# Windowed attention: the output projection of two token blocks at once, in every second step

**Profiler page.** The page is one execution under the profiler, slowest core; times in us unless marked ns, Lnnn a source line. Parts: engine busy times, 40 slices in busy tenths (PEclk is TensorE's granted clock), DMA queues, the critical chain, the costliest instruction groups (busy, mean ns, idle before and its releaser), DMA issues.

```text
span 4276.3 us, 184664 instructions
## 1 busy us (share of the span) xinstructions
PE 3854.5 (90%) x69664; PEld 2915.8 (68%) x69664; DVE 2784.7 (65%) x5516; ACT 2818.1 (66%) x10635; POOL 2166.5 (51%) x2032
## 2 busy tenths in 40 slices
PE   8999967999878999879998889998789998799988
PEld 5777735888537888447886368884478874588863
DVE  4444335888547888457886368884478874588853
ACT  4555525888437888247886268884378882588852
POOL 1000036677435776346776157773457753567720
PEclk8999978999889999889999889998899999899998
DMA  1000023455214555034553035551245540355520
GB/s 36 0 0 0 0 75 84 125 129 129 73 44 107 128 128 125 26 84 117 128 128 104 23 98 128 128 128 56 60 108 128 128 110 26 82 124 128 128 77 20
DMA packets 209997, 368.43 MB, mean 86 GB/s; under 512 B 23922, under 2 KB 83571, under 8 KB 207251
## 3 DMA queue, kind: packets, MB, share of 16 engines
q1 hardware_dynamic: 209812, 365.98, 33.3%
HBM read 235.74 MB, written 104.99 MB: 80 GB/s over the span
## 4 chain that ended last, share of the span: by engine, by line
PE 81%; issue 6%; DVE 4%; ACT 3%; DMA 2%; POOL 2%; SPq 1%; DVEq 0%; POOLq 0%; ACTq 0%
PE tr L1150 16%; PE po L1246 8%; PE pj L1131 7%; PE po L1223 7%; PE sc L1205 6%; PE pj L1133 6%; PE pj L1132 6%; PE po L1291 3%; PE sc L1064 3%; PE sc L1200 2%; PE tr L1047 2%; PE po L1102 1%; DMA xs_lo<-XL 1%; ACT t L565 1%; PE pj L1279 1%
## 5 line engine op out<-in xcount | busy, mean ns | idle before, releaser
L471 POOL TENSOR_TENSOR t<-t,rn 128x512 f32<-128x512 f32 x768 | 794.4, 1045 | 636.3 <-ACT rn L654 620.8
L464 POOL TENSOR_TENSOR t<-t 128x512 f32<-128x512 f32 x768 | 987.9, 1286 | 237.3 <-DVE t L865 236.7
L665 ACT ACTIVATE pr<-sc,nbias 128x64 f32<-128x64 f32 x3072 | 944.7, 342 | 168.4 <-DVE nbias L872 167.8
L665 ACT ACTIVATION_READ_ACCUMULATOR pr<-sc,nbias 128x1 f32 x3072 | 716.5, 233 | 0.0
L863 DVE TENSOR_TENSOR t<-pj,tab 128x512 f32<-128x512 f32 x768 | 526.9, 686 | 247.2 <-ACT sq L612 234.9
L1131 PE MATMUL pj<-w_hi,xs_hi 128*128 128x512 f32 x1152 | 571.0, 496 | 125.7 <-DMA xs_lo<-XL 97.3
L612 ACT ACTIVATE sq<-pj 128x512 f32<-128x512 f32 x768 | 483.2, 629 | 140.8 <-PE pj L1133 137.3
L847 DVE TENSOR_REDUCE ss<-sq 128x8 f32<-128x512 f32 x768 | 520.0, 678 | 45.0 <-ACT sq L612 44.8
L1132 PE MATMUL pj<-w_lo,xs_hi 128*128 128x512 f32 x1152 | 467.6, 406 | 7.2 <-issue 7.2
L1133 PE MATMUL pj<-w_hi,xs_lo 128*128 128x512 f32 x1152 | 469.6, 408 | 0.0
L1150 PE MATMUL tr<-ident,t 128*128 128x128 f32 x3072 | 452.7, 281 | 14.9 <-POOL t L471 13.4
(11 more groups left out here) (145 smaller groups left out, 6872.8 us busy)
## 6 DMA issues: line engine op xcount, KB each, us to landing
vW<-v_rows SPq DMA_DIRECT2D x384, 512.0 KB
v_rows<-vN SPq DMA_DIRECT2D x192, 512.0 KB, 2.6
tab<-in_tab SPq DMA_DIRECT2D x6, 2048.0 KB, 11.1
xs_hi<-N SPq DMA_DIRECT2D x384, 32.0 KB, 5.0
xs_lo<-XL SPq DMA_DIRECT2D x384, 32.0 KB, 4.6
X<-in_wqkv SPq DMA_DIRECT2D x6, 1536.0 KB, 7.4
wo<-in_wo SPq DMA_DIRECT2D x6, 512.0 KB, 3.7
X<-in_x SPq DMA_DIRECT2D x2, 1024.0 KB, 6.0
```

The source lines that it names most:

```text
L464: pool.tensor_tensor(t1[:, n, :], t1[:, n, :], t2[:, n % 2, :], ALU.add).then_inc(added, 1)
L471: pool.tensor_tensor(each, each, rn[:, n, :].unsqueeze(2).broadcast_to([P, 8, DH]), ALU.mult).then_inc(rotated, 1)
L665: last = act.activation(pr[:, p, a, :], sc[a][:, KEYS * p:KEYS * p + KEYS], ACT.Exp, bias=nbias[:, u:u + 1], accum_out=rsum[:, u:u + 1])
```

**Timings so far.**

- time, median of 3: 4292.26 us (4285.04 to 4301.16)
- profiled execution, time / span: 4278.1 us / 4276.3 us
- mean granted TensorE clock: 0.934 of full speed
- TensorE matmuls busy: 3854.5 us (90%)
- TensorE weight loads busy: 2915.8 us (68%)
- VectorE busy: 2784.7 us (65%)
- ScalarE busy: 2818.1 us (66%)
- GpSimd busy: 2166.5 us (51%)
- output projection, matmuls: 385.7 us in 3072 passes

**Reference program.**

```python
def attn_layer(x, Wqkv, qs, ksc, Wo):
    qkv = x @ Wqkv                       # 128 -> 3 x 1024
    q, k, v = jnp.split(qkv, 3, -1)
    q, k, v = (sh(q), sh(k), sh(v))      # 16 heads of 64
    q = l2norm(q) * qs
    k = l2norm(k) * ksc
    ...
    q = q * cos * scale + rotate_half(q) * sin * scale
    k = k * cos * inv + rotate_half(k) * sin * inv
    out = local_attention(q, k, v)       # windows of 32 queries, 64 keys, softmax
    out = out.transpose(0, 2, 1, 3).reshape(b, n, INNER)
    return out @ Wo                      # 1024 -> 128
for i in range(DEPTH):                   # DEPTH = 6
    x = attn_layer(shift_tokens(x), Wqkv[i], q_scale[i], k_scale[i], Wo[i]) + x
    x = ffn_layer(shift_tokens(x), ln_g[i], ln_b[i], W1[i], b1[i], W2[i], b2[i]) + x
```

**Change tried.** In steps of even parity the output projection is done for blocks s-4 and s-3 together, with 256 columns in a matmul, and so is the addition to Y; steps of odd parity have neither. The tile oT becomes twice as large, one half for each of the two blocks. The semaphores count pairs, and the odd steps no longer wait for y_done before the head outputs.

```diff
-        oT = sb("oT", [P, PAIRS, BLK])
+        oT = sb("oT", [P, PAIRS, 2, BLK])
...
                 def turned_o(a):
 
-                    if since >= 4:
-                        act.wait_ge(y_ready, g - 3)
+                    if since >= 5 and par == 1:
+                        act.wait_ge(y_ready, (g - 3) // 2)
                     act.wait_ge(oT_ready, 2 * g + a - 5)
-                    act.copy(oT[:, 4 * a:4 * a + 4, :],
+                    act.copy(oT[:, 4 * a:4 * a + 4, 1 - par, :],
                              tr_bank["o", a][:, :].rearrange("p (a n) -> p a n", n=BLK)).then_inc(oT_copied, 1)
...
-                if tail:
-                    at = block_col(s - 3)
-
-                    dve.wait_ge(y_ready, g - 2)
-                    dve.tensor_tensor(Y[:, bass.ds(at, BLK)], po[0][:, 0:BLK], Y[:, bass.ds(at, BLK)],
+                if tail and par == 0:
+                    at = block_col(s - 4)
+
+                    dve.wait_ge(y_ready, (g - 2) // 2)
+                    dve.tensor_tensor(Y[:, bass.ds(at, 2 * BLK)], po[0][:, 0:2 * BLK], Y[:, bass.ds(at, 2 * BLK)],
                                       ALU.add).then_inc(y_done, 1)
...
-                    if tail:
-                        pe.wait_ge(y_done, g - 2)
+                    if tail and par == 0:
+                        pe.wait_ge(y_done, (g - 2) // 2)
...
-                if tail:
+                if tail and par == 0:
 
                     pe.wait_ge(oT_copied, 2 * g - 4)
                     for p in range(PAIRS):
-                        last = pe.matmul(po[0][:, 0:BLK], wo[:, p, :], oT[:, p, :], start=(p == 0),
+                        last = pe.matmul(po[0][:, 0:2 * BLK], wo[:, p, :],
+                                         oT[:, p, :, :].rearrange("p b n -> p (b n)"), start=(p == 0),
                                          stop=(p == PAIRS - 1))
                     last.then_inc(y_ready, 1)
```

More of the change, by code:

```diff
@@ L156, in program @@
         a_pT = vW[:, 1, :, :].rearrange("p a (b n) -> p (a b) n", n=BLK)
-        a_qk = oT[:, :, :].rearrange("p a n -> p (a n)")[:, 0:2 * (BLK + 192)].rearrange("p (b n) -> p b n", b=2)
+        a_qk = oT[:, :, :, :].rearrange("p a b n -> p (a b n)")[:, 0:2 * (BLK + 192)].rearrange("p (b n) -> p b n", b=2)
         a_v = room[:, 3, 0:512].rearrange("p (b w n) -> p b w n", b=2, w=2)
```

**Effect.** New time over old: 1.0332, so slower.

The changed kernel took 4429.11 us (median of 4 runs, 4422.59 to 4462.0) against 4293.43 us for the kernel before on the same chip (4285.04 to 4301.16). The ratio is 1.0332, with a 95% interval of 1.0277 to 1.0386: the change costs 136 us. The prediction was 4432 us, within 4385 to 4462.

A forecast was written before the change was run, and what follows sets the result against it. TensorE bounds the 13.3 us step, ScalarE's chain 0.2 us below. Pairs grow from 26.66 to 28.25 us, 96 x 1.6 = 154 us, trimmed to 140 for shorter streams and earlier copies: 4432 us, 8 in 10 between 4385 and 4462.

The forecast's parts named there:

- no work is taken off TensorE: Output projection on TensorE: sixteen 128-column passes, 1.79 us a step, become sixteen wider ones, about 3.58 us every second step.
- the doubled projection: Sixteen 256-column passes on TensorE in every second step: 0.22 to 0.23 us each, 3.4 to 3.7 us together.
- the light step: Step without output projection: 1.79 us less on TensorE, but ScalarE's chain holds it at about 13.15 us.
- one wait of 1.6 us for the copy of kW: In the step without projection, TensorE waits some 1.6 us for ScalarE's second copy of kW.
- TensorE sets the pace: Steady step before the change: TensorE has no gap, 13.36 of 13.36 us busy, so it bounds the step.
- ScalarE's ring 0.2 us below: Chain from ScalarE's exponentials through the second copy of kW, transposes, mask and scores: period about 13.15 us, 0.2 below the step.
- the long step: Step with the output projection for two blocks: 13.33 + 1.79 = 15.1 us, bound by TensorE.
- the sum as 96 equal pairs: Whole kernel: 1.6 us more in each of 16 pairs of steps in 6 layers, 96 x 1.6 = 154 us.

**Why the prediction was right, and which of its steps were not.**

**The main cause.** The change moves TensorE's work for the output projection from every step into every second one. The step that has it twice is bound by TensorE and grew from 13.3 to 14.80 us. The step that lost it is held by a ring: TensorE's work from the scores to the next step's first q, k, v projection, then ScalarE's in-order list of squares, exponentials and copies, then the transposes and the next scores. It shrank only to 13.21 us. A pair of steps went from 26.6 to 28.01 us. It is the unevenness and not the wide form: with the same 256-column matmuls, but half the head pairs in each step, the kernel took 4298.34 us, 1.0025 times the kernel before, where the change gave 1.0332. This makes up about 107 of the 152 us between the two profiled spans (136 us between the medians); another 34 us lie at the ends of the six stages.

**Right: no work is taken off TensorE.** The forecast for the doubled projection was 3.4 to 3.7 us. It takes 3.46 us of the path, 0.216 us a pass, where sixteen passes of 128 columns took 1.79, 0.112 each. So a pair of steps is spared 0.12 us, and the halved number of weight loads buys nothing else. The Trainium skill ("TensorE: Matmul & The Clock Gate", section "Wait — 56ns, not 53.3ns?") gives a warm bf16 matmul N / 2.4 GHz and about 2.5 ns from start to start; an estimate from that page is 56 ns for 128 columns and 109 ns for 256, and the float32 passes here take twice these, 112 and 216 ns.

**Right: the light step gives almost nothing back.** The forecast was that it would stay at about 13.15 us; it is 13.21. The cause was right too: with two of ScalarE's four last exponentials left out in the light steps, the changed kernel fell from 4429.11 to 4390.79 us and its light step from 13.21 to 12.67 us, while the same cut in the kernel before did nothing (4286.69 against 4286.06 us). It was not one wait of 1.6 us for the copy of kW, though: the trace of the light step shows TensorE waiting 0.27 and 0.25 us for VectorE and then 0.25 us for that copy, with the rest hidden under the recorded durations.

**Wrong: "TensorE sets the pace", with ScalarE's ring 0.2 us below.** TensorE's gapless row was read as the limit. With seven of the eight projection matmuls left out, 1.57 us of TensorE's work in every step, a step still took 13.27 us, so the ring is as long as the step of 13.3 us. It is TensorE's own list that lies below, by the 0.15 us for which it waited for ScalarE's copy of kW in each step. The two limits are that close, and either cut alone left the pair of steps at 26.6 us; only the cut in the projection and the cut of two exponentials together shortened it, to 26.15 us. The ring was also drawn wrongly. It was said to start at ScalarE's exponentials after the scores; the chain of waits of the relieved kernel runs over TensorE from the scores up to the next step's first projection, and only from there over ScalarE's squares, exponentials and copies. Its period was put at 13.15 us and is 13.27. (The copy's end at 1012.46 and the pieces behind it, 0.50, 0.43 and 1.51 us, make 1014.90 and not 1014.95, so by its own rows the period would have been 13.11 us.) The light step's length came out right because the two readings differ by only a tenth of a microsecond.

A row of matmuls without a gap did not mean that TensorE's work was the limit. A pass is recorded as 275 ns and the next one starts 112 ns after it, so waits of up to 0.16 us leave no gap between the recorded durations. The Trainium skill says so of a neighbouring question: "Perfetto Trace Analysis", in its opening note, calls matmul busy time a bad metric of how close a kernel is to its roofline, because matmuls are pipelined. The trace agrees: with 1.57 us of matmuls taken out of a step, the busy row fell by only 0.7 us (13.3 to 12.62), and the weight loads by 1.7 (11.3 to 9.59).

**Mis-sized: the long step.** It was priced at 13.33 + 1.79 = 15.1 us and is 14.80. The doubled projection adds 3.46 - 1.79 = 1.67, and the transposes of pr, which waited about 0.15 us for the copy of kW before, no longer do (0.87 us for the eight, against 1.00 to 1.03).

**Wrong: the sum as 96 equal pairs.** The forecast multiplied 1.6 us by 16 pairs in each layer. A stage has fewer steady pairs, since its first steps take 14 to 22 us each anyway and its last two are nearly empty. From the first to the last scores a stage grew by 17.9 us, not 26; at 28.01 - 26.6 = 1.4 us a pair that is the worth of some 13 pairs. What filled the gap to the measured 136 us was a cost that the prediction did not have.

**Missing: the end of the stage.** The last step is short of work for all engines, so the doubled projection lies bare on the path there. And the step before it has no projection at all now, so TensorE is idle more, and the granted clock of the stretch from the last scores to the layer norm was 0.61 of full speed against 0.79 in the first layer. The two levels are 1.2 and 2.4 GHz, so this is some 24 us of 30.49 at the lower one, against some 10 of 23.85. In the first layer the doubled projection took 5.83 us there against 3.62 in a steady step, and the last projection matmul of a stage starts 5.7 us later than before, in a mean of six. With only the last two steps put back to single projections the kernel took 4408.64 us (1.0295 of the kernel before, 1.0254 to 1.0335, an interval that overlaps the changed kernel's), and this start came 4.4 us earlier. That the lower clock follows from the emptier step, and is not chance, is argued and not shown. By the Trainium skill ("TensorE: Matmul & The Clock Gate", section "What's actually happening") the throttled level is the default and activity releases it; the trace agrees, since the stretch in which TensorE is idle for longer (11.95 us against 7.54, 3.06 of it in one piece in the step that lost its projection) has the lower clock.

So the total came out within 3 us by luck, because two errors offset each other: too much for the steady pairs (140 us forecast, 107 found) and nothing for the ends of the stages (34 us found).

**What to carry to other kernels.**

In a software pipeline whose engines are tied within each step, batching an operation into every second step pays only if the other engines can run ahead: otherwise the pair costs the longer step of the one kind and the other limit of the other. To get the wider form without that, split the batched work by another axis, so that each step keeps its share (here half the head pairs in each step; it lost only 0.25%, and gained nothing either, as TensorE's work was not what held the step). And look at the steps that drain the pipeline, where nothing hides the doubled piece.
An engine without a gap is a candidate for the limit and not proof of it. Waits shorter than what pipelined matmuls hide leave no gap, so compare the start-to-start distances too. Where a second chain is within a few per cent, expect relief on either alone to be worth nothing.

**What the runs showed of the hardware.**

Taking matmuls away made a kernel slower: with 1.57 us of TensorE's work out of each of 192 steps, the time rose from 4286.06 to 4312.29 us (ratio 1.0066, 1.0036 to 1.0097). Its steady steps were unchanged (13.27 us), its mean granted clock was lower (0.916 against 0.929 in the medians of 8 and 23 runs), and the ends of its stages were longer by 3.2 us each, 19 us in all. Sparse TensorE work in the thin stretches, at the lower of the two clock levels, is what goes with this in the trace; that it is the sole cause was not isolated.

The code ahead of the first layer is the same in all kernels, and yet took from 671.7 us to 695.9 us from trace to trace until the first layer's scores, with 157 us of it at 1.2 GHz in the trace of the kernel before and 242 us in that of the same kernel with two exponentials left out of every second step. A single pair of traces is therefore good to some 20 us in the total, while the steady pair was 26.56 to 26.60 us in the traces of all four kernels at that limit; the latter are what to compare.
